# Count stage of a graph kernel: one-hot products and chunk matmuls of two tiles alternate on TensorE in half tiles instead of whole tiles

**Trace summary.** How to read it: one execution, slowest core, us unless ns; L and a number is a source line. 1 busy time by engine, 2 the same in 40 slices (tenths; PEclk the granted TensorE clock), 3 DMA queues, 4 the chain that set the end, 5 groups by cost and what they waited for, 6 DMA issues and landing times.

```text
span 1513.5 us, 20834 instructions
## 1 busy us (share of the span) xinstructions
PE 1375.3 (91%) x6449; PEld 720.5 (48%) x6449; DVE 661.5 (44%) x1375; ACT 436.1 (29%) x813; POOL 118.7 (8%) x183
## 2 busy tenths in 40 slices
PE   3289859999999998999999999999999999938997
PEld 2135535444444455544444444444444555515675
DVE  2388786444444432222222222222222455567666
ACT  0133355334433432111111111111111222225644
POOL 1132630000000000000000000000000000003121
PEclk9689976777777789999999999999999999959999
DMA  3400021110011101122222222222222111020001
GB/s 129 131 24 1 9 85 32 32 32 29 24 32 32 31 21 53 33 74 74 75 74 74 74 74 74 74 74 74 74 74 75 63 64 57 17 63 18 18 20 30
DMA packets 42107, 80.18 MB, mean 53 GB/s; under 512 B 2350, under 2 KB 21971, under 8 KB 42074
## 3 DMA queue, kind: packets, MB, share of 16 engines
q1 hardware_dynamic: 40596, 78.01, 16.0%
q10 hardware_dynamic: 1078, 1.43, 0.3%
q0 software_dynamic: 400, 0.33, 0.1%
HBM read 59.95 MB, written 19.81 MB: 53 GB/s over the span
## 4 chain that ended last, share of the span: by engine, by line
PE 79%; DVE 7%; issue 5%; ACT 4%; SPq 3%; DMA 2%; POOL 1%; DVEq 0%; ACTq 0%; POOLq 0%
PE ps L1487 45%; PE ps L1410 13%; PE ps L1395 10%; PE ps L1600 3%; ACT big L717 2%; SPq L347 2%; PE ps L1468 2%; DMA region<-in_src 1%; PE ps L1532 1%; PE ps L1449 1%; PE ps L1582 1%; PE ps L1321 1%; PE ps L1287 1%; ACT big L722 1%; PE ps L1282 1%
## 5 line engine op out<-in xcount | busy, mean ns | idle before, releaser
L1487 PE MATMUL ps<-big,region 125*128 125x512 f16 x3125 | 678.4, 379 | 0.0
L1487 PEld LDWEIGHTS ps<-big,region 125*128 125x128 fp8e4 x3125 | 305.6, 98 | 363.5
L958 DVE SCALAR_TENSOR_TENSOR region<-ps,deg,region 125x256 f32<-125x256 f32 x125 | 60.5, 484 | 512.5 <-ACT region L609 512.5
L609 ACT ACTIVATE region<-ps,deg 125x256 f32<-125x256 f32 x150 | 71.0, 473 | 615.8 <-PE ps L1487 441.2
L1410 PE MATMUL ps<-big,region 125*128 125x512 f16 x625 | 199.0, 493 | 0.0
L1395 PE MATMUL ps<-region 128*128 128x125 f16 x625 | 147.7, 409 | 10.4 <-DVE deg L978 10.4
L1410 PEld LDWEIGHTS ps<-big,region 125*128 125x128 fp8e4 x625 | 75.7, 121 | 118.8 <-issue 80.0
L625 ACT ACTIVATE region<-ps 125x375 fp8e4<-125x375 f32 x200 | 118.8, 594 | 34.7 <-PE ps L1395 30.0
L1395 PEld LDWEIGHTS ps<-region 128*128 128x128 f16 x625 | 87.6, 140 | 66.4 <-DVE deg L978 10.5
L936 DVE TENSOR_TENSOR region<-region 128x3072 f16<-128x3072 f16 (+1 forms) x50 | 97.5, 1992 | 4.8 <-PE ps L1395 4.1
L524 POOL COPY acc<-region 125x256 f32 x25 | 10.0, 400 | 1101.9 <-ACT region L686 1101.9
(11 more groups left out here) (241 smaller groups left out, 991.3 us busy)
## 6 DMA issues: line engine op xcount, KB each, us to landing
region<-counts SPq DMA_DIRECT2D x125, 390.6 KB
counts<-region SPq DMA_DIRECT2D x25, 390.6 KB
windows<-region SPq DMA_DIRECT2D x1, 3328.0 KB, 13.8
x<-in_x SPq DMA_DIRECT2D x5, 625.0 KB
term_dram<-acc SPq DMA_DIRECT2D x1, 3125.0 KB
out<-region SPq DMA_DIRECT2D x25, 125.0 KB
big<-in_e_w SPq DMA_DIRECT2D x4, 512.0 KB, 3.9
w_kv<-in_w_kv ACTq DMA_DIRECT2D x1, 512.0 KB, 3.6
```

Of the source, the lines that this page charges most:

```text
L609: act.activation(lo_part[:, j, :], banks(j % 3)[0:P, D:2 * D], ACT.Copy, scale=deg[0:P, bass.ds(at, 1)]).then_inc(S["low_part"], 1)
L958: dve.scalar_tensor_tensor(u_sum[:, j, :], banks(j % 3)[0:P, 0:D], deg[0:P, bass.ds(at, 1)], lo_part[:, j, :], ALU.mult, ALU.add).then_inc ...
L1487: ins = mm(banks(j % 3)[:, :], stage[0:P, j, 128 * c:128 * c + 128].bitcast(F8), u[src][:, c, :], start=(c == 0), stop=(c == T - 1))
```

**Old kernel.**

| What | Value |
|---|---|
| Time, median of 3 runs | 1514.53 us (1512.84 to 1514.66) |
| Profiled execution, span of its core | 1513.5 us |
| Mean granted TensorE clock of the profiled execution | 0.906 of full speed |
| TensorE matmul (PE), busy | 1375.3 us, 91% of the span |
| TensorE weight load (PEld), busy | 720.5 us, 48% |
| VectorE (DVE), busy | 661.5 us, 44% |
| ScalarE (ACT), busy | 436.1 us, 29% |
| One-hot products, line 1395, 625 of them | 147.7 us busy |
| Chunk matmuls of the count stage, line 1410, 625 of them | 199.0 us busy |
| Share of the chain that ended last, lines 1410 and 1395 | 13% and 10% |

**Reference program.**

```python
def _spmm(h, src, dst, inv_deg):
    agg = jax.ops.segment_sum(h[src], dst, num_segments=h.shape[0])
    return agg * inv_deg[:, None]
...
x = silu(xn @ W_in.T + b_in)            # 3125 x 256
term = out = x
for i in range(1, 7):                   # six steps
    term = _spmm(term, src, dst, inv_deg) / float(i)
    out = out + term
x = out @ W_out.T + b_out
```

**Change tried.** TensorE's order in the count stage is cut in half tiles. For tile n it does batches 0 to 3 (12 products), then chunks 0 to 11 of tile n-1, then batches 4 to 7 (13 products), then chunks 12 to 24 of tile n-1. The number of products and chunks, their operands and their banks stay as they are; the waits ahead of the chunks come before the first 12. The first tile's products still stand alone, and the last tile's chunks run in one piece after the stage. No other engine's program changes.

```diff
+CHUNKS = (0, 0, 0, 12, 0, 0, 0, 13)
+assert sum(CHUNKS) == T
...
-            def products(n):
-                for b, size in enumerate(BATCHES):
-                    h = 2 * b // NB
-                    if b % (NB // 2) == 0:
-                        pe.wait_ge(S["oh_ready"], 2 * n + h + 1)
-                    pe.wait_ge(S["batch_out"], NB * n + b + 1)
-                    g = sum(BATCHES[:b]) - HALVES[0] * h
-                    for s in range(size):
-                        ins = mm(banks(4 + b % 4)[:, P * s:P * s + P], oh[h][:, 1, :, g + s], oh[h][:, 0, 0:P, g + s],
-                                 start=True, stop=True)
-                    ins.then_inc(S["batch_done"], 1)
-
-            def first_step(n, j):
-
-                pe.wait_ge(S["batch_out"], 4 + NB * n + NB)
-                pe.wait_ge(S["sum_ready"], n + 1)
-                apart(pe)
-                for c in range(T):
+            def count_batch(n, b):
+
+                h = 2 * b // NB
+                if b % (NB // 2) == 0:
+                    pe.wait_ge(S["oh_ready"], 2 * n + h + 1)
+                pe.wait_ge(S["batch_out"], NB * n + b + 1)
+                g = sum(BATCHES[:b]) - HALVES[0] * h
+                for s in range(BATCHES[b]):
+                    ins = mm(banks(4 + b % 4)[:, P * s:P * s + P], oh[h][:, 1, :, g + s], oh[h][:, 0, 0:P, g + s],
+                             start=True, stop=True)
+                ins.then_inc(S["batch_done"], 1)
+
+            def first_chunks(n, j, c0, c1):
+
+                if c0 == 0:
+                    pe.wait_ge(S["batch_out"], 4 + NB * n + NB)
+                    pe.wait_ge(S["sum_ready"], n + 1)
+                    apart(pe)
+                for c in range(c0, c1):
...
                     ins = mm(banks(j % 3)[:, :], stage[0:P, j, 128 * c:128 * c + 128].bitcast(F8), u[0][:, c, :],
                              start=(c == 0), stop=(c == T - 1))
-                ins.then_inc(S["tile_done"], 1)
-
-            for j in range(R):
-                products(j)
+                if c1 == T:
+                    ins.then_inc(S["tile_done"], 1)
+
+            def first_step(n, j):
+                first_chunks(n, j, 0, T)
+
+            def count_and_step(n, j):
+
+                at = 0
+                for b in range(NB):
+                    count_batch(n, b)
+                    if CHUNKS[b]:
+                        first_chunks(n - 1, (j - 1) % R, at, at + CHUNKS[b])
+                        at += CHUNKS[b]
+
+            for b in range(NB):
+                count_batch(0, b)
+            for j in range(1, R):
                 if j == 2:
                     pe.wait_ge(S["kvbd_ready"], KC)
-                if j:
-                    first_step(j - 1, j - 1)
+                count_and_step(j, j)
             with pe.Fori(1, ROUNDS) as i:
                 for j in range(R):
-                    products(R * i + j)
-                    first_step(R * i + j - 1, (j - 1) % R)
+                    count_and_step(R * i + j, j)
```

**Effect.** The kernel now needs 2.6% less time.

The changed kernel takes 1474.99 us (median of 4 runs, 1471.97 to 1477.37) against 1514.6 us (1512.84 to 1515.06): a ratio of 0.9742, 95% interval 0.9723 to 0.9760, or 39.6 us less. The span of the profiled execution went from 1513.5 to 1475.1 us and its mean granted TensorE clock from 0.906 to 0.944.

What follows compares the result with a forecast made beforehand. The prediction took TensorE to bound the count stage, with chunks slowed by a low clock. 2.49 us less a tile over 24 tiles gives 60 us, less 12 us is 48 us: 1466 us, range 1450 to 1512 us.

Steps and rivals of the forecast that it cites:

- The low clock costs the products nothing: Count stage's one-hot products: they keep five per 0.7 us at either clock, so a low clock costs them nothing.
- A tile takes 11.16 us when the clock stays up: Count-stage tile with the clock at 1.00: 25 x 0.217 + 5.73 = 11.16 us, 2.49 us less.
- the 60 us that were worked out for a clock that never falls: Count stage: 2.49 us less a tile over 24 interleaved tiles, if the clock stays at 1.00.
- 12 us off for a few falls: Count stage: 12 us taken off the 60 us for a low clock at its start and a few falls.
- the forecast of 48 us: Whole kernel: the predicted saving, 60 us less 12 us.
- No new wait: Count stage: one-hots and evictions are due no earlier relative to their batches, so no new wait was expected.
- The rival: Count stage: low clock persists, a tile takes 16.43 us, 2.78 us more, kernel 1581 us; chance of slower 0.11.

**Why the prediction was right.**

**The main cause.** The change saves 39.6 us because TensorE's granted clock falls in fewer tiles; nothing else in the stage got faster. The count stage's chunk matmuls took 194.9 us before and 157.2 us after, from start to start, and its one-hot products 143.4 and 142.9 us. Before, the clock went to 0.50 (1.2 GHz) in the 25 products of every tile, and some 12 of the 25 chunks behind them ran at 0.428 us each in place of 0.217. With halves, after a start at the low clock, it falls in every second tile only. Where it does not fall a tile takes 11.16 us, where it does 12.74 us, and before it took 13.65 us.

**That it is the clock, and not the hand-offs, is shown from both sides.** With the same alternation points but one chunk between the product halves in place of 12, the clock fell in every tile again and the kernel took 1515.09 us, the time of before. With the old order and twelve useless matmuls strewn into each tile's products, the clock stayed up, 25 chunks took 5.42 us in place of 7.92, and 63 us of added work cost 6.6 us. Nor did TensorE lose time at the switches before: 25 products took 5.73 us from start to start, and 5.70 us with halves.

**"The low clock costs the products nothing": right.** In the kernel before, the stage opens with 50 products in 11.52 us from start to start, 0.230 us each, with the clock at 0.50:

```profile
225.86 11.70 PE L1395 MATMUL ps<-region 128*128 128x125 f16 x50 [10.39 <-DVE deg L978]
230.00:235.00 5.00, 5.00 (x23) 3.10 (x22) 3.92 (x6) 4.03 (x8) 0.00 (x0) 0.50 0.10 24
```

With quarters (four stretches of 6 or 7 products a tile, with 6 or 7 chunks between), which kept the clock at 1.00 from 240 to 500 us, six products took 1.36 us, about 0.227 us each. So the gain is in the chunks. The page "TensorE: Matmul & The Clock Gate" of the Trainium skill, in the section "Wait — 56ns, not 53.3ns?", gives 426.7 and 215.7 ns for back-to-back matmuls of 512 columns at the two clocks; the traces here agree, with 0.428 and 0.217 us a chunk.

**"A tile takes 11.16 us when the clock stays up": right.** Halves show it in the tiles without a fall, and quarters in every tile from 240 to 500 us: 11.16 us, and 1457.91 us for the kernel. That is 56.9 us below the kernel before, against the 60 us that were worked out for a clock that never falls.

**"12 us off for a few falls": too small, with a term that was guessed.** The prediction reasoned that product stretches of 2.75 and 2.98 us are shorter than the 4.0 us after which the clock had fallen in the products before, and took 12 us off the 60 for a low clock at the stage's start and a few falls. That reasoning did not hold for the longer stretch: the clock fell at the end of 13 products in every second tile, 11 times in the steady part, and 13 chunks then took 4.60 us in place of 2.99. With the two slow chunk stretches at the stage's start (4.83 and 4.65 us in place of 2.77 and 2.99) that makes 11 x 1.61 + 2.06 + 1.66 = 21.4 us. So 60 - 21.4 = 38.6 us was to be had, and 39.6 us was measured; the forecast of 48 us was 8 us too good. Comparing lengths of product stretches is not enough to tell where the clock falls: with two useless matmuls after every six products, in the old order, no stretch of products in these tiles took more than about 1.6 us, and the clock still fell in many tiles (1515.26 us).

**"No new wait": right for TensorE, wrong for the engines behind it.** TensorE shows no idle time from 240 to 500 us. ScalarE's evictions now wait for products for 55.6 us from 300 to 500 us (13.4 us before) and VectorE's one-hots for 35.6 us (none before), which costs nothing, because TensorE sets the pace.

**The rival did not occur: that each half's products still bring the clock down and 12 or 13 chunks are too few to raise it for long (1581 us).** The clock came back within each stretch of 13 chunks behind a fall, and the 12 products and 12 chunks that followed did not bring it down again.

**What to carry to other kernels.**

Where a matmul loop mixes matmuls that do not speed up with TensorE's clock and matmuls that do, read the granted clock by short stretches before looking for waits: a TensorE that is shown 100% busy can still lose time to a low clock, here 2.49 of the 13.65 us of a tile. Interleave the two kinds finely enough that the clock never falls, and check it in the trace; here the finer cut (quarters) cost nothing and was worth 17.1 us more than halves. One chunk matmul between two stretches of products was not enough (1515.09 us), and neither were two useless matmuls after every six products. Four after every six kept the clock up, so the interleaved work need not be useful for that; but only useful work turns it into time.

**What was not expected of the hardware.**

The falls lock to the loop. With halves the 13 slow chunks begin at 361.81, 385.69, 409.58, 433.48 and 457.38 us: every second tile, 23.9 us apart, though every tile runs the same instructions. Two tiles of equal work take 12.74 and 11.16 us in turn. Why the clock falls in every second tile, and not in each or in none, no run here shows.

The page "TensorE: Matmul & The Clock Gate" of the Trainium skill, in the section "HAM oscillation — how this bites in real kernels", ties falls of the clock in a loop to TensorE standing idle for data. This case differs: TensorE is shown busy for 260.00 of 260.00 us from 240 to 500 us in the kernel before, and its clock still falls in every tile, during one-hot products of 128 x 125 that take 0.229 us each. Why such a product takes as long at either clock was not tried.
